# Float32 products in place of three half-precision ones, in the routers and experts of a two-layer graph and mixture-of-experts kernel

## The chip, the cores and the metric

One core of a Trainium2 chip. The time is device microseconds of one execution of the program; for the kernel before, the median of three executions.

## The reference

Two layers, each an attention over 128 graphs of 64 nodes and a mixture of experts over the 8192 tokens of 256 numbers. All is float32.

```python
x = x + gnn0(layernorm(x), adj)        # attention inside each graph, elu
x = x + moe0(layernorm(x))             # out = tokens + sum of 2 experts, gelu, hidden 256
x = x + gnn1(layernorm(x), adj)
x = x + moe1(layernorm(x))             # 2 of 8 experts, relu, hidden 512

logits = tokens @ router.T             # 8 experts; top 2, their softmax weights
h = act(tokens @ w1[e] + b1[e])        # for the chosen experts alone in the kernel
y = h @ w2[e] + b2[e]
```

## The kernel before, in words

`build` writes one program of five engine queues; semaphores order them. The loop over `L` in each engine's block runs the two layers one after the other: attention, router stage, routing tables, experts. Tokens lie in 64 tiles of 128.

**Half precision in three products.** Where a float32 product is wanted, the kernel before splits each factor in a half-precision high part and a half-precision remainder (the weights scaled by 64, `WSCALE`), and adds three products: high x high, low x high, high x low. The attention is not split: `project` (L781), `edges` (L788, L789) and `attend` (L809) multiply float32 directly, and `turn_x` (L768) transposes float32.

**Weights.** In the first layer SyncE brings each expert's two matrices to `stage_w`, and GpSimd's `cut_weights` (L570 to L574) scales and splits them into `WREG` beside the attention. In the second layer ScalarE's `high_part` (L1071, L1072) and GpSimd's `low_part` (L609) do so for the first four experts beside the attention. For the other four, whose place in `WREG` (`ring0`) serves as a buffer until the router stage is over, TensorE's `low_part` (L906, L907) makes the remainders beside the routing tables, and `ranks` (L912, L913) stands behind some of these on TensorE.

**Router stage.** For each pair of token tiles ScalarE normalises both tiles into `y32` (`normalise`, L1100), VectorE casts the pair to half precision (`cut_tokens`, L1433), GpSimd subtracts to get the remainder (L643), TensorE transposes eight half-precision blocks (`turn_tokens`, L839), VectorE (three pairs of four, L1437) or ScalarE (the fourth, L1152) copies them out of PSUM, and TensorE makes eight small products for the logits one pair later (`logits`, L852; 16 or 8 columns). SyncE stores the split tokens: in the first layer to `split_tokens`, from which the experts gather, in the second beside each token's row in `token_rows`. Most of the pairs run in a loop of eight pairs.

**Routing tables.** VectorE makes the slots: a slot is 256 tokens of one expert. The first layer has 64 such slots, the second two phases of 32 (first choice, second choice). Four more per phase are mixed, 128 tokens each of two experts. The expert's number is known only as a register value, so weights are addressed dynamically.

**Experts.** GpSimd gathers a slot's token rows by indirect DMA (L667, L678). On TensorE a slot is `output(s)`, `turn_over(s+3)`, `hidden(s+2)`: `turn_over` (L953) transposes eight half-precision blocks; VectorE's `copy_T` (L1717) takes them to `tT`; `hidden` (L970) multiplies first weights, held, by tokens of 256 columns, 12 instructions in the first layer and 24 in the second; ScalarE's `activate` (L1205) applies Gelu or Relu; VectorE's `cut_hidden` (L1723, L1725) splits the result; `output` (L984) multiplies it, held, by second weights of 256 columns, 12 or 24 instructions; VectorE's `copy_out` (L1735) adds the bias. In the first layer SyncE stores the slot. In the second `add_to_row` (L1748) adds it to the token's row; after the first phase SyncE stores the rows to `first_rows`, and in the second phase GpSimd gathers rows from there and scatters them to the output (L695). Most slots run in loops of four (first layer) or eight slots (second); the first and last of a phase are straight code.

Of the kernel before, what the change touches and what calls it, by code (L numbers as in the profile page):

```python
# [15 lines left out]
P = 128  # L16
GRAPHS = 128
NODES = 64
D = 256
# [21 lines left out]
TURNS = [(n - 2) // m for n, m in zip(BIG, TURN)]  # L41
# [9 lines left out]
WSCALE = 64.0  # L51
# [15 lines left out]
def build(nc, x_in, adj, W_gnn, a_gnn, router, gate_b, gate_bias, w1, b1, w2, b2, out):  # L67

    ctx = ExitStack()
    with ctx:  # L70
# [9 lines left out]
        single_layer = {"pool_diag": 0, "pool_rstd": 0, "mask_ready": 0, "scaled": 0, "act_diag": 1, "rstd_ready": 1, "high_ready": 1, "x_plus_y": 0,  # L80
                        "combined": 0, "gates_ready": 1, "row_done": 1, "low_mm": 1, "low_done": 1, "squares_done": 1, "mean_ready": 1, "var_ready": 0}


        table = nc.dram_tensor("split_tokens", (TOKENS, 2 * D), F16, kind="Internal").ap()
# [7 lines left out]
        WREG = sb("WREG", [P, E * 8 * HID[1]], F16)  # L92
        ident = sb("ident", [P, P])
        ident16 = sb("ident16", [P, P], F16)
        minus16 = sb("minus16", [P, P], F16)
# [20 lines left out]
        rt16 = sb("rt16", [P, 2 * KC * 2 * E], F16)  # L116
# [42 lines left out]
        stage_w = sb("stage_w", [P, 2048])  # L159
# [5 lines left out]

        ring0 = WREG[:, 4 * 8 * HID[1]:].bitcast(F32)

        y32, yT, y16 = ring0[:, 0:8 * D], ring0[:, 8 * D:12 * D].bitcast(F16), ring0[:, 16 * D:32 * D].bitcast(F16)
# [15 lines left out]
        gat = carve(SV * D, 0).bitcast(F16)  # L184
        tT = carve(2 * 2 * SLOT).bitcast(F16)
        hid = carve(2 * 4 * SLOT)
        hid_hi = carve(4 * SLOT).bitcast(F16)
        hid_lo = carve(4 * SLOT).bitcast(F16)
        o_sb = carve(SV * D)

        def token_row(k, start, n):
# [32 lines left out]
        tables_ready, mask_ready, pool_diag, pool_rstd, scaled, split_done, yl_ready = by_pool = [sem2(n) for n in (  # L224
            "tables_ready", "mask_ready", "pool_diag", "pool_rstd", "scaled", "split_done", "yl_ready")]

        xT_mm, Wh_mm, E_mm, PT_mm, H_mm, yT_mm, logit_mm, rank_mm, inv_mm, T_mm, h_mm, o_mm, low_mm = by_pe = [sem2(n) for n in (
            "xT_mm", "Wh_mm", "E_mm", "PT_mm", "H_mm", "yT_mm", "logit_mm", "rank_mm", "inv_mm", "T_mm", "h_mm", "o_mm", "low_mm")]

        (act_diag, exp_done, PT_ev, Wh_ev, elu_exp, xT_ev, y_ready, high_ready, e2_ready, h_act, x_plus_y, yT_act, low_done, squares_done) = by_act = [sem2(n) for n in (  # L230
            "act_diag", "exp_done", "PT_ev", "Wh_ev", "elu_exp", "xT_ev", "y_ready",
            "high_ready", "e2_ready", "h_act", "x_plus_y", "yT_act", "low_done", "squares_done")]

        (combined, var_ready, rstd_ready, sm_ready, norm_ready, relu_added, x_done, rs2_ready, hi_ready, yT_ev, gap_ready,
         msum_ready, gates_ready, hot_ready, slots_ready, T_ev, h_high, h_split, o_ev, row_done, mean_ready) = by_dve = [sem2(n) for n in (
            "combined", "var_ready", "rstd_ready", "sm_ready", "norm_ready", "relu_added", "x_done", "rs2_ready", "hi_ready",
            "yT_ev", "gap_ready", "msum_ready", "gates_ready", "hot_ready", "slots_ready", "T_ev", "h_high", "h_split", "o_ev", "row_done", "mean_ready")]
# [75 lines left out]

        def w1_at(L, e, hl, kc, fc):
            return cut(WREG, e + ((hl * KC + kc) * HID[L] + fc * P), P)

        def w2_at(L, e, hl, fc):
            return cut(WREG, e + (4 * HID[L] + (hl * (HID[L] // P) + fc) * D), D)

        def weight_parts(L, e, k):  # L320

            n = 2 * HID[L]
            return (stage_w[:, n * k:n * (k + 1)],) + tuple(cut(WREG, e * (4 * n) + (2 * k + h) * n, n) for h in range(2))

        slot_regs = {}
# [1476 lines left out]
```

## Time and profile before

| | us |
|---|---|
| three executions | 1400.82, 1407.22, 1410.7 |
| median | 1407.22 |
| the profiled execution | 1409.24 |
| its span on the core | 1407.4 |

| engine | busy us | share of the span |
|---|---|---|
| TensorE, matmuls (PE) | 1089.5 | 77% |
| TensorE, weight loads (PEld) | 894.1 | 64% |
| VectorE (DVE) | 969.7 | 69% |
| ScalarE (ACT) | 545.0 | 39% |
| GpSimd (POOL) | 697.1 | 50% |

Matmuls are pipelined: a row's duration for one instruction holds its way through the array, so the time that one takes from the next is read from a run of several, or from the chain of work that ended last. PEclk is the share of TensorE's full clock that was granted. The stages of the span are, in order: first attention to about 157 us, first router stage to 218, tables to 282, first experts to 520, second attention to 780, second router stage to 841, tables to 907, second experts to the end.

### The profile page before, as it was taken

How to read it: one execution, taken by the hardware profiler on the slowest of the kernel's cores; microseconds unless marked ns; L12 is line 12 of the kernel's file. 1: busy time of each engine (PE TensorE's matmuls, PEld its weight loads, DVE VectorE, ACT ScalarE, POOL GpSimd, SP SyncE). 2: the span in 40 equal slices, each digit the busy share in tenths (PEclk: the TensorE clock that was granted, in tenths of full speed). 3: DMA queues.
4: the chain of work that ended last, by engine and by line, in shares of the span. 5: the costliest groups of instructions: out<-in, count | busy, mean ns of one | idle time of the engine just before them, and what ended most of it. 6: DMA issues, size and time to landing. Idle time of an engine off the chain costs nothing.

```text
span 1407.4 us, 31672 instructions
## 1 busy us (share of the span) xinstructions
PE 1089.5 (77%) x9392; PEld 894.1 (64%) x9393; DVE 969.7 (69%) x1904; ACT 545.0 (39%) x1223; POOL 697.1 (50%) x752
## 2 busy tenths in 40 slices
PE   6999572479999962557777576589999997798995
PEld 5777461468888851345565462478889885577874
DVE  5888888847777752558898889656666655456664
ACT  3666475422222221556777674022222221122221
POOL 3577474155555527547671470242433126666752
PEclk9999755589999995779889769599999999889998
DMA  9311241045555543225452653565767434333430
GB/s 283 56 45 44 85 155 55 12 118 160 159 156 164 159 130 104 67 69 157 119 152 70 181 178 90 48 189 156 201 183 196 126 107 133 114 111 121 124 110 12
DMA packets 126096, 172.53 MB, mean 123 GB/s; under 512 B 35109, under 2 KB 94000, under 8 KB 125744
## 3 DMA queue, kind: packets, MB, share of 16 engines
q0 software_dynamic: 28288, 83.03, 21.7%
q1 hardware_dynamic: 89504, 88.22, 20.5%
q10 hardware_dynamic: 8208, 0.07, 1.0%
q8 instruction: 53, 0.87, 0.3%
q14 instruction: 43, 0.35, 0.1%
HBM read 100.87 MB, written 71.44 MB: 122 GB/s over the span
## 4 chain that ended last, share of the span: by engine, by line
PE 53%; issue 20%; DVE 11%; POOL 4%; ACT 4%; another core or an unknown queue 4%; DMA 1%; DVEq 1%; POOLq 0%; ACTq 0%; SPq 0%
PE bank L970 20%; PE bank L984 19%; PE bank L781 5%; PE bank L953 4%; POOL WREG L643 2%; DVE X L1306 1%; PE bank L809 1%; ACT b_bc L1043 1%; DVE arena L1653 1%; DVE stats L1296 1%; DVE arena L1654 1%; PE bank L799 1%; DVE arena L1658 1%; DVE X L1387 1%
## 5 line engine op out<-in xcount | busy, mean ns | idle before, releaser
L1205 ACT ACTIVATE arena<-bank,b1T 128x256 f32<-128x256 f32 (+1 forms) x464 | 176.0, 457 | 567.5 <-PE bank L970 346.3
L970 PE MATMUL bank<-arena,WREG 128*128 128x256 f16 (+1 forms) x2784 | 325.4, 270 | 18.6 <-issue 15.4
L984 PE MATMUL bank<-WREG,arena 128*128 x2544 | 309.1, 275 | 36.1 <-issue 30.1
L984 PEld LDWEIGHTS bank<-WREG,arena 128*128 128x128 f16 x2544 | 245.7, 98 | 81.3 <-issue 50.6
L970 PEld LDWEIGHTS bank<-arena,WREG 128*128 x2784 | 254.8, 100 | 60.5 <-issue 28.5
L1723 DVE CAST arena<-arena 128x1024 f16<-128x1024 f32 (+1 forms) x140 | 84.3, 602 | 204.6 <-ACT arena L1205 166.3
L667 POOL DMA_INDIRECT arena<-split_tokens,gather_row x136 | 129.7, 954 | 140.6 <-PE bank L953 60.5
L781 PE MATMUL bank<-wg_sb,arena 128*128 128x258 f32 x512 | 143.0, 428 | 46.8 <-ACT arena L1016 32.1
L595 POOL DMA_INDIRECT WREG<-expert_outputs,pos_both x128 | 127.3, 995 | 98.6 <-PE bank L768 37.7
L678 POOL DMA_INDIRECT X<-token_rows,gather_row x72 | 74.2, 1031 | 178.5 <-DMA first_rows<-X 85.6
L781 PEld LDWEIGHTS bank<-wg_sb,arena 128*128 128x128 f32 x512 | 104.1, 212 | 71.8 <-ACT arena L1016 36.3
L1725 DVE TENSOR_TENSOR arena<-arena 128x1024 f16<-128x1024 f32 (+1 forms) x140 | 135.3, 966 | 4.8
L1735 DVE SCALAR_TENSOR_TENSOR arena<-bank,b_bc 128x512 f32<-128x512 f32 (+1 forms) x152 | 97.1, 645 | 43.1 <-PE bank L984 27.6
L678 POOL DMA_INDIRECT X<-first_rows,gather_row x72 | 75.6, 1050 | 84.4 <-DMA first_rows<-X 45.4
L1717 DVE COPY arena<-bank 128x1024 f16<-128x1024 f16 x140 | 95.5, 683 | 24.8 <-issue 11.4
L695 POOL DMA_INDIRECT out<-X,scatter_row x72 | 81.7, 1135 | 55.9 <-DVE X L1748 37.0
L1027 ACT ACTIVATE arena<-bank,minus_one,cols 128x258 f32<-128x258 f32 x128 | 71.2, 565 | 72.0 <-remote 27.0
L643 POOL TENSOR_TENSOR WREG<-WREG 128x512 f16<-128x512 f32 x64 | 75.2, 1185 | 47.5 <-DVE WREG L1433 47.5
L809 PE MATMUL bank<-arena 128*128 128x256 f32 x256 | 71.1, 412 | 22.0 <-ACT arena L1057 14.6
L1306 DVE SCALAR_TENSOR_TENSOR X<-WREG,cols,X 128x256 f32<-128x256 f32 x128 | 66.1, 574 | 16.5 <-DMA WREG<-expert_outputs,pos_both 16.0
L809 PEld LDWEIGHTS bank<-arena 128*128 128x128 f32 x256 | 51.7, 207 | 39.9 <-issue 17.4
L839 PE MATMUL bank<-ident,WREG 128*128 128x128 f16 x512 | 61.4, 294 | 19.1 <-POOL WREG L643 18.5
(204 smaller groups left out, 1522.2 us busy)
## 6 DMA issues: line engine op xcount, KB each, us to landing
first_rows<-X SPq DMA_DIRECT2D x72, 257.0 KB
expert_outputs<-arena SPq DMA_DIRECT2D x68, 256.0 KB
X<-in_x SPq DMA_DIRECT2D x16, 512.0 KB
split_tokens<-WREG SPq DMA_DIRECT2D x16, 512.0 KB, 2.9
stage_w<-in_L_ffn_W SPq DMA_DIRECT2D x16, 512.0 KB
token_rows<-X SPq DMA_DIRECT2D x8, 1024.0 KB
token_rows<-WREG SPq DMA_DIRECT2D x16, 512.0 KB, 3.9
stage_w<-in_L_ffn_w SPq DMA_DIRECT2D x16, 256.0 KB, 2.7
```

Source lines behind the costliest of these rows:

```text
L595: nc.gpsimd.indirect_dma_start(out=ring0[:, o:o + D], out_offset=None, in_=yslots, in_offset=bass.IndirectOffsetOnAxis(ap=pos_i[k][:, t:t ...
L643: nc.gpsimd.tensor_tensor(y16_4[:, 2 * q:2 * q + 2, D:2 * D], y32_4[:, 2 * (q % 4):2 * (q % 4) + 2, :], y16_4[:, 2 * q:2 * q + 2, 0:D], AL ...
L667: nc.gpsimd.indirect_dma_start(out=gat[:, u * 512:(u + 1) * 512], out_offset=None, in_=table, in_offset=bass.IndirectOffsetOnAxis(ap=gathe ...
L678: nc.gpsimd.indirect_dma_start(out=token_row(ST * j + a, 0, ROW), out_offset=None, in_=first_rows if f else token_rows, in_offset=bass.Ind ...
L781: last = mm(Wh_bank(t), xT[:, b:b + P], wg(L, c, 0, WA), start=c == 0, stop=c == KC - 1)
L809: last = mm(bank[6 + q % 2][:, a * D:(a + 1) * D], probsT[:, j * P:(j + 1) * P], Wh[g % 2][:, j * WA:j * WA + D], start=True, stop=True)
L970: last = mm(hb, w1_at(L, ea, wh, kc, fc), tT[:, tb:tb + width], start=n == 0, stop=n == 3 * KC - 1)
L984: last = mm(ob[a], hsrc[:, h0:h0 + P], w2_at(L, e[a % len(e)], wh, fc), start=fc == 0 and n == 0, stop=fc == FC - 1 and n == 2)
L1205: ins = A(hid[:, h0:h0 + width], bank[2 + 2 * (u % 2) + fc // 2][:, b0:b0 + width], ACT.Gelu if L == 0 else ACT.Relu, bias=cut(b1T, ea * F ...
L1717: V.tensor_copy(tT[:, (u % 2) * 4 * SLOT:(u % 2 + 1) * 4 * SLOT], bank[u % 2][:].bitcast(F16)).then_inc(T_ev[L], 1)
L1725: tt(hid_lo[:, hb:hb + FC * SLOT], hid[:, hb:hb + FC * SLOT], hid_hi[:, hb:hb + FC * SLOT], ALU.subtract).then_inc(h_split[L], 1)
L1735: ins = stt(o_sb[:, o0:o0 + width].rearrange("p (a d) -> p a d", d=D), bank[6 + u % 2][:, a * width:(a + 1) * width].rearrange("p (a d) -> ...
```

## The change

Routers and experts of both layers multiply plain float32 factors once. Weights go by DMA directly to `WREG` as float32, unscaled, without staging; `cut_weights`, `high_part` and both `low_part`s are gone, and the second layer's last four experts are loaded after the token stores. The tokens are stored, gathered and transposed as float32: the same bytes, half as many transposes. In the router stage ScalarE normalises the even tile of a pair and VectorE the odd one; the cast and GpSimd's subtraction are gone. `cut_hidden` is gone, and `output` reads `hid` itself. ScalarE copies each slot's first weights (512 columns in the first layer, 1024 in the second) from `WREG`, dynamically addressed, to one of two fixed buffers, `w1_now`, two slots ahead of the activation it follows; `hidden` reads those.

```diff
-TURNS = [(n - 2) // m for n, m in zip(BIG, TURN)]
+TURNS = [(n - 4) // m for n, m in zip(BIG, TURN)]
...
-        WREG = sb("WREG", [P, E * 8 * HID[1]], F16)
+        WREG = sb("WREG", [P, E * 4 * HID[1]])
...
+        w1_now = [w1_spare, carve(TOPK * KC * HID[1])]
...
-                    sp.wait_ge(split_done[L], at(2 * e + k - 1))
-                    fetch_weights(e, k)
...
-                        cut_weights(g - 1, 0)
-                        cut_weights(g - 1, 1)
...
                 def turn_tokens(i, q):
-                    pe.wait_ge(yl_ready[L], at(i * 8 + q + 1))
+                    pe.wait_ge(y_ready[L], at(i * 8 + q + 1))
+                    pe.wait_ge(half_ready[L], at(i * 8 + q + 1))
                     yT_copied(pe, L, i, q - 2)
-                    for j in range(8):
-                        last = nc.tensor.transpose(bank[q % 2][:, j * (P // 2):(j + 1) * (P // 2)].bitcast(F16),
-                                                   y16[:, (8 * q + j) * P:(8 * q + j + 1) * P], ident16[:])
+                    for j in range(4):
+                        last = nc.tensor.transpose(bank[q % 2][:, j * P:(j + 1) * P], y32[:, (4 * q + j) * P:(4 * q + j + 1) * P], ident[:])
...
-                        for yh, kc in ((0, 0), (1, 0), (1, 1), (0, 1)):
-                            n = E if yh else 2 * E
...
+                        for kc in range(KC):
+                            b = ((q - 1) % 2 * 4 + 2 * a + kc) * P
+                            last = mm(cut(bank[2 + a], p * E, E), yT[:, b:b + P], rt_sb[:, (L * KC + kc) * E:(L * KC + kc + 1) * E],
+                                      start=kc == 0, stop=kc == KC - 1)
...
                 def hidden(s, u, e):
                     loop_wait(pe, T_ev[L], at(s + 1))
+                    loop_wait(pe, w1_copied[L], at(s + 1))
...
                             for kc in range(KC):
-                                for wh, yh in ((0, 0), (0, 1), (1, 0)):
-                                    tb = ((u % 2) * 4 + yh * KC + kc) * SLOT + a * width
-                                    last = mm(hb, w1_at(L, ea, wh, kc, fc), tT[:, tb:tb + width], start=n == 0, stop=n == 3 * KC - 1)
-                                    n += 1
+                                tb = ((u % 2) * KC + kc) * SLOT + a * width
+                                last = mm(hb, w1_at(L, u, a, kc, fc), tT[:, tb:tb + width], start=kc == 0, stop=kc == KC - 1)
...
-                            for n, (hsrc, wh) in enumerate(((hid_hi, 0), (hid_lo, 0), (hid_hi, 1))):
-                                h0 = hb + fc * SLOT + a * P
-                                last = mm(ob[a], hsrc[:, h0:h0 + P], w2_at(L, e[a % len(e)], wh, fc), start=fc == 0 and n == 0,
-                                          stop=fc == FC - 1 and n == 2)
+                            h0 = hb + fc * SLOT + a * P
+                            last = mm(ob[a], hid[:, h0:h0 + P], w2_at(L, e[a % len(e)], fc), start=fc == 0, stop=fc == FC - 1)
...
+                def copy_w1(u, e):
+                    for a, ea in enumerate(e):
+                        ins = A(w1_now[u % 2][:, 2 * F * a:2 * F * (a + 1)], cut(WREG, ea * (4 * F), 2 * F), ACT.Copy)
+                    ins.then_inc(w1_copied[L], 1)
...
                     if u + 2 < SLOTS[L]:
                         activate(s + 2, u + 2, es[2])
+                    if u + 4 < SLOTS[L]:
+                        copy_w1(u + 4, es[4])
...
-                    if u + 1 < SLOTS[L]:
-                        cut_hidden(s + 1, u + 1)
                     copy_out(s, u, i, es[0])
```

## Rows read from the trace of the kernel before

**Rows 1.** The page, chain that ended last by line, share of span

```profile
PE bank L970 20%; PE bank L984 19%; PE bank L781 5%; PE bank L953 4%; POOL WREG L643 2%; DVE X L1306 1%; PE bank L809 1%; ACT b_bc L1043 1%; DVE arena L1653 1%; DVE stats L1296 1%; DVE arena L1654 1%; PE bank L799 1%; DVE arena L1658 1%; DVE X L1387 1%
```

**Rows 2.** Stretch, length, busy of PE, PEld, DVE, ACT, POOL; clock, DMA share, GB/s

```profile
182.00:218.00 36.00, 31.36 (x401) 27.16 (x400) 31.93 (x45) 27.84 (x50) 29.40 (x26) 0.50 0.55 184
...
282.00:520.00 238.00, 218.17 (x2216) 191.07 (x2216) 165.07 (x276) 59.60 (x145) 124.72 (x131) 0.98 0.50 147
...
802.00:841.00 39.00, 31.54 (x432) 27.04 (x432) 32.54 (x46) 29.75 (x54) 31.22 (x27) 0.64 0.60 196
...
907.00:1142.00 235.00, 222.29 (x2173) 194.64 (x2174) 148.64 (x224) 60.39 (x164) 77.58 (x75) 0.97 0.59 165
1142.00:1398.00 256.00, 221.31 (x2046) 183.63 (x2043) 144.24 (x217) 57.28 (x156) 155.39 (x143) 0.95 0.37 110
```

**Rows 3.** Chain in a slot of the first layer: start us, us, what

```profile
355.63 1.31 PE bank L984 x12
...
357.39 1.31 PE bank L970 x12
...
361.76 0.73 issue
```

**Rows 4.** Chain in a slot of the second layer

```profile
1061.23 2.62 PE bank L970 x24
1063.86 2.62 PE bank L984 x24
1066.47 0.45 PE bank L953 x8
```

**Rows 5.** Float32 on TensorE, full clock: timeline, chain, one line's instructions (ns)

```profile
60.97 1.03 PE L809 MATMUL bank<-arena 128*128 128x256 f32 x4
...
85.44 0.44 PE bank L768 x4
...
L809 PEld LDWEIGHTS bank<-arena x40: 187/189/190, 105.6 to 143.0; 128*128 128x128 f32 x40
L809 PE MATMUL bank<-arena x40: 377/379/380, 105.8 to 143.2; 128*128 128x256 f32 x40
```

**Rows 6.** Chain in a mixed slot of the second layer

```profile
1113.18 3.08 PE bank L970 x48
```

**Rows 7.** ScalarE: groups of instructions, timeline, one line's instructions

```profile
L1205 ACT ACTIVATE arena<-bank,b1T 128x256 f32<-128x256 f32 x384 | 154.0, 473 | 519.5 <-PE bank L970 298.4 <-remote 103.1 <-issue 89.1
L1072 ACT ACTIVATE stage_w<-stage_w 128x1024 f32<-128x1024 f32 x8 | 8.4, 1048 | 0.0
...
585.69 1.28 ACT L1049 ACT_TABLE_LOAD   x1
...
L1016 ACT ACTIVATE arena<-bank x6: 574/578/597, 539.5 to 585.1; 128x512 f32<-128x512 f32 x6
```

**Rows 8.** First router stage: one line's instructions, then the timeline of one pair

```profile
L643 POOL TENSOR_TENSOR WREG<-WREG x27: 1151/1156/1272, 179.1 to 216.8; 128x512 f16<-128x512 f32 x27
...
187.56 1.03 PE L839 MATMUL bank<-ident,WREG 128*128 128x128 f16 x8
...
188.54 0.38 PE L852 MATMUL bank<-rt,WREG 128*128 128x16 f16 x8
```

**Rows 9.** Float32 weight loads at the low clock, timeline

```profile
148.77 0.34 PEld L789 LDWEIGHTS bank<-arena,ident 128*128 128x128 f32 x1 [0.52 <-issue]
...
156.39 1.78 PEld L799 LDWEIGHTS bank<-ident,arena 64*64 64x64 f32 x32 [4.72 <-DVE arena L1381]
```

**Rows 10.** Groups of instructions: weight splitting, and the row transfers of a slot

```profile
L609 POOL TENSOR_TENSOR WREG<-stage_w,WREG 128x1024 f16<-128x1024 f32 x8 | 17.0, 2132 | 37.4 <-ACT stage_w L1072 37.3
...
L906 PE MATMUL bank<-stage_w,ident 128*128 128x512 f32 x32 | 19.2, 686 | 10.5 <-ACT WREG L1172 9.2 <-ACT WREG L1184 1.2
...
L695 POOL DMA_INDIRECT out<-X,scatter_row x72 | 81.7, 1135 | 55.9 <-DVE X L1748 37.0 <-issue 18.9
L678 POOL DMA_INDIRECT X<-first_rows,gather_row x72 | 75.6, 1050 | 84.4 <-DMA first_rows<-X 45.4 <-issue 14.6 <-PE bank L953 10.4
```

More of the change, by code:

```diff
@@ L312, in rows, with w1_at, w2_at @@
             return a.rearrange("p (one m) -> p one m", one=1).to_broadcast([P, n, a.shape[1]])
[L314 to L323, printed above, removed]
+        def w1_at(L, u, a, kc, fc):
+            o = (a * KC + kc) * HID[L] + fc * P
+            return w1_now[u % 2][:, o:o + P]
+        def w2_at(L, e, fc):
+            return cut(WREG, e + (2 * HID[L] + fc * D), D)
         slot_regs = {}
@@ L667, in gather @@
                     nc.gpsimd.indirect_dma_start(
-                        out=gat[:, u * 512:(u + 1) * 512], out_offset=None, in_=table,
+                        out=gat[:, u * D:(u + 1) * D], out_offset=None, in_=table,
                         in_offset=bass.IndirectOffsetOnAxis(ap=gather_row[:, t:t + 1], axis=0)).then_inc(gathered[u // ST], 16)
@@ L895, in _ @@
                 pe.wait_ge(yT_act[L], at(TILES // 8))
-                def low_part(j):
-                    stage, hi, _ = weight_parts(1, E // 2 + j // 2, j % 2)
-                    pe.wait_ge(high_ready[1], at(E + 1 + j + 1))
-                    for h in range(2):
-                        half = slice(h * 512, (h + 1) * 512)
-                        if j:
-                            pe.wait_ge(low_done[1], at(2 * (j - 1) + h + 1))
-                        mm(bank[(5, 6)[h]][:], ident[:], stage[:, half], start=True, stop=False)
-                        mm(bank[(5, 6)[h]][:], minus16[:], hi[:, half], start=False, stop=True).then_inc(low_mm[1], 1)
                 def ranks(f, picks):
@@ L917, in _ @@
                 else:
-                    for j in range(2):
-                        low_part(j)
                     ranks(0, M1)
-                    low_part(2)
                     ranks(1, M2)
-                    for j in range(3, E):
-                        low_part(j)
-                    pe.wait_ge(low_done[1], at(2 * E))
                 for g in range(PAIRS // BATCH):
@@ L994, in slot @@
                         hidden(s + 2, u + 2, es[2])
-                pe.wait_ge(split_done[L], at(E if L else 2 * E))
+                for k in range(2):
+                    pe.wait_ge(weights_loaded[k][L], 16 * E)
                 pe.wait_ge(tables_made[L], at(2))
-                first = of_slots(pe, slot_block, L, phase(0, L, 2), 8 * F)
+                first = of_slots(pe, slot_block, L, phase(0, L, 2), 4 * F)
                 turn_over(0, 0, 0)
@@ L1188, in _ @@
+                for q in range(4, 7):
+                    normalise(0, q)
+                copy_yT(3)
+                normalise(0, 7)
+                act.wait_ge(rs2_ready[L], at(2))
+                with act.Fori(1, TILES // 16) as i:
+                    for q in range(8):
+                        if q % 4 == 3:
+                            copy_yT(i * 8 + q - 4)
+                        normalise(i, q)
+                copy_yT(TILES // 2 - 1)
                 act.wait_ge(gap_ready[L], at(1))
@@ L1219, in _ @@
                 act.wait_ge(tables_made[L], at(2))
-                first = of_slots(act, slot_expert, L, phase(0, L, 2), 1)
+                for k in range(2):
+                    act.wait_ge(weights_loaded[k][L], 16 * E)
+                first = of_slots(act, slot_expert, L, phase(0, L, 4), 1)
+                for s in range(2):
+                    copy_w1(s, first[s])
                 for s in range(2):
                     activate(s, s, first[s])
-                all_slots(act, L, slot_expert, 1, 2, slot)
+                    copy_w1(s + 2, first[s + 2])
+                all_slots(act, L, slot_expert, 1, 4, slot)
         @block.vector
```

227 lines of the change are left out of this document (68 added, 159 removed).

## The prediction

> **What bounds the kernel now.** I read the chain that ended last by line first, then the busy time by stage, then the chain inside one slot of either expert loop, then single instructions for prices. The chain's two longest entries are the expert matmuls of `hidden` (L970) and `output` (L984), 39% of the span between them [rows 1]. The stages agree: in the first layer's experts TensorE is busy 218 of 238 us, in the second layer's two phases 222 of 235 and 221 of 256, and no other engine comes near [rows 2]. Inside a slot nothing else appears at all. A slot of the first layer is 12 products in 1.31 us, 12 in 1.31 and the same eight transposes as in the second, 0.45, together 3.07 us, and once in four slots a gap of 0.73 us where the loop turns [rows 3, 4]. A slot of the second layer is 24 in 2.62, 24 in 2.62 and 0.45, together 5.69 [rows 4]. So in half of the span TensorE's own instructions set the pace, and what the change does to them decides. The router stages are different: there TensorE is busy 31 of 36 us, but so are VectorE and GpSimd, at a granted clock of 0.50 [rows 2].
>
> **Expert products.** Removed are, for each product of 128 x 128 weights with 256 columns, three half-precision instructions; added is one float32 product. The price of that one stands in the trace: `attend` (L809) makes two float32 products with 256 columns, and they are four instructions; their run lasts 1.03 us and one instruction 0.379, so one follows the other after (1.03 - 0.379)/3 = 0.217 us, and a product costs two of them, 0.434 us [rows 5]. Three half-precision instructions cost 3 x 0.109 = 0.327 [rows 4]. The float32 weight load of 0.189 us [rows 5] is shorter than the 0.217 and lies beside the matmul before it. Four float32 transposes hold the chain for 0.44 us at full clock, one instruction each, so 0.11 apart [rows 5]; four of them cost what eight half-precision ones do.
> First layer, 64 slots of one expert: 16 instructions x 0.217 = 3.47 in place of 2.62, so 64 x 0.85 = **+54.5 us**.
> Second layer, 64 such slots: 32 x 0.217 = 6.94 in place of 5.24, so 64 x 1.70 = **+109 us**.
> Twelve slots with two experts: `hidden` now has instructions of 128 columns; before, 48 took 3.08 us [rows 6]. No row shows a plain float32 product of 128 columns. From below it is the float32 transpose, 0.11 an instruction, from above the full load of 0.189 [rows 5]. I take the first, the same load and width: 32 x 0.11 = 3.5 (+0.4) and +0.85 for `output`, so 1.3 in each of eight slots; half of that, 0.65, in the four of the first layer; **+13 us** (upper end +39).
>
> **ScalarE's copies.** In each slot ScalarE copies 512 or 1024 columns of first weights. A copy of 1024 took 1.05 us, and four activations of the second layer at most 4 x 0.47 = 1.9 [rows 7], so 2.9 us beside a slot of 7.4; the first layer half of either beside 3.9. `copy_w1(s+4)` comes behind the activation of slot s+2 on ScalarE and is needed by `hidden(s+4)`, more than a slot later. Were a function table reloaded at every change between Gelu and Copy, it would be 1.28 us twice a slot, and the first layer's ScalarE would stand at about 4.1 us, level with TensorE. The trace excludes it: six copies ran from 539.5 to 585.1 us, after the Gelu stage, and the next load came only at 585.69 for Exp [rows 7]. Priced at nothing, under TensorE. VectorE loses the two cuts of `hid`, and what it keeps per slot is short of the slot as before: nothing.
>
> **Routers.** Per pair of token tiles the old loop takes (216.8 - 179.1)/26 = 1.45 us, GpSimd's subtraction (1.16) and the wait for VectorE's cast; TensorE's share is 1.03 for eight transposes and 0.38 for eight logit products [rows 8], both at the low one of the clock's two levels, 1.2 GHz (granted 0.50 [rows 2]). The cast and GpSimd's step go. TensorE gets four float32 transposes and four float32 products with 8 columns, which are eight instructions that consist of little but a float32 weight load. At the low level I give a float32 transpose twice its 0.11 [rows 5], 0.22, so four are 0.87. No row shows a float32 product so narrow. From below, 32 float32 loads of 64 x 64 went by in 1.78 us, 0.056 each, so 0.11 for 128 columns; from above a lone float32 load lasted 0.34 [rows 9]. The nearest row is the float32 transpose at 0.22, the same load with more columns behind it; half way between it and the 0.11 is 0.165, and 8 x 0.165 = 1.32. A pair then costs 2.19 us of TensorE alone, more than any other engine has in it (VectorE half a normalisation and three copies of four, about 1 us; ScalarE the like). About 27 pairs a layer lie in the part where nothing but this runs: 54 x 0.74 = **+40 us** (from 54 x 0.3 = +16, loads at 0.11, to 54 x 2.14 = +116, loads at 0.34; -8 if the clock were at its upper level, 2.4 GHz, there, which I doubt, as TensorE issued back to back for most of the old loop and it stayed at the lower).
>
> **What goes elsewhere.** Splitting the weights leaves: 17 us of GpSimd (L609) and two copies of 8.4 us of ScalarE in the second layer's attention, the sixteen `low_part` products with their 19 us of float32 TensorE work before the second routing [rows 7, 10]. In the attention loops the chain runs over VectorE, whose work stays; I give -6 us (0 to -17) there and -2 in the first layer. `ranks` no longer waits behind `low_part`, and the logits need two VectorE steps fewer: -4 us (0 to -8). The later loads of half the second layer's weights go out behind the token stores, eight of 512 KB, in the 66 us between the second token stage and the experts [rows 2], in which a rate like the 184 GB/s of the first token stage moves them in 23; nothing.
>
> **Waits that TensorE's longer slots cover.** TensorE is idle 20 + 13 + 35 us in the three expert stages [rows 2]. Loop turns, and code that arrives late, stay; waits for gathered rows shrink, as GpSimd's four row transfers of a slot (2 x 1.05 + 2 x 1.14 [rows 10], and gaps) come to about 5.6 us, level with the old slot and well under the new. I take -28 us of the 68 (bounds -5 and -55).
>
> **Sum.** 54.5 + 109 + 13 + 40 - 8 - 4 - 28 = +176 us. The profiled execution took 1409.2 us (span 1407.4); the median of the runs is 1407.2, two less. 1409 + 176 = **1585 us**, 12.5% slower.
>
> **Rivals.**
> *Narrow products are cheap.* If a float32 weight load costs no more than 0.11 us, the router stages give +16 in place of +40, and if the clock rises there, -8: 1537 to 1561. For it: the 64 x 64 rows; against: the lone load of 0.34 [rows 9]. The Trainium skill, "TensorE: Matmul & The Clock Gate", section "LDWEIGHTS (loading the stationary operand)", has a load last its columns over 1.2 GHz, by my estimate 107 ns for 128; by that the time would be this rival's upper end.
> *Narrow products are dear.* Loads at 0.34 in the routers and at 0.189 in the mixed slots: +76 and +26, so about 1687. For it: the durations of single loads; against: the 64 x 64 loads follow each other faster than that [rows 9].
> *Faster: a float32 product costs one instruction here.* Then a slot of the second layer is 16 x 0.217 + 0.44 = 3.9 us, GpSimd's 5.6 binds its second phase, and the first phase saves 32 x 1.8 = 57, the first layer 35 (down to the 2.5 us of its two gathers), the routers still lose 20: about 1330. It decides below 0.32 us a product: 1536 products are moved, and 0.327 is what they cost now. Against it stands every plain float32 line: two instructions a product [rows 5].
> *Waits cover more.* If all 68 us of idle went, 40 more than I took, 1545; against it, loop turns are not waits for data.
>
> **Chances.** Forecast 60% (1560 to 1640, its own bounds on stalls and attention), cheap 17%, dear 15%, waits cover more 4%, faster 3%, near no change 1%. Leaving out what lies under 1540 and over 1650 drops about 2 in 10, so the range is 1540 to 1650. A measurement of this kernel tells about 1% from no change: faster by more 3%, within 1%, slower by more 96%.
>
> **What the profile of the changed kernel would show.** The chain inside a slot still TensorE alone, 16 + 16 instructions in about 3.5 + 3.5 us in the second layer and half in the first; the four transposes 0.44. The router loop at 2.2 us a pair, TensorE without idle time and a clock of 0.5; a clock of 1.0 or a pair of 1.5 us is the cheap rival. ScalarE's copies at 1.05 us without table loads between; were they what TensorE waits for, the copies' price is wrong. Less idle time of TensorE in the second layer's second phase. It is wrong as a whole if expert instructions follow each other faster than 0.2 us.

## The result and the profile after

| | kernel before | changed kernel |
|---|---|---|
| median us | 1407.52 (1400.82 to 1410.7, 10 runs) | 1592.33 (1584.75 to 1594.61, 10 runs) |
| ratio, 95% interval | 1 | 1.1306 (1.1283 to 1.133) |
| span of the profiled execution | 1407.4 | 1593.3 |

The change costs 185 us; the forecast was 1585, 7 us less. The sum came out right by luck: two of its terms were wrong by about 50 us each and cancelled. The trace shows it when the span is cut where the same work begins in both kernels: the first and last token transpose of a router stage, the first and last product of `output` in an expert stage (what stands ahead of the first `output` counts to the tables), and between the two phases of the second layer the start of one `output`. Times are us of the two profiled executions.

| stage | before | after | difference | forecast |
|---|---|---|---|---|
| first attention | 163.2 | 160.4 | -2.8 | -2 |
| token stages (routers), both layers | 55.5 + 55.0 | 80.8 + 82.1 | +52.4 | +40 |
| routing tables, both layers | 70.3 + 77.7 | 70.0 + 78.3 | +0.3 | -4 |
| experts of the first layer | 228.8 | 266.4 | +37.6 | |
| experts of the second, both phases | 224.6 + 252.7 | 264.9 + 268.6 | +56.2 | |
| all experts | 706.1 | 799.9 | +93.8 | +148.5 (54.5 + 109 + 13 - 28) |
| second attention | 267.4 | 309.3 | **+41.9** | **-6** |
| end | 12.3 | 12.4 | +0.1 | |
| sum | 1407.4 | 1593.2 | +185.8 | +176 |

`hidden` is now L903 (before L970), `output` L915 (L984), `turn_over` L887 (L953), the token transposes of the router L795 (L839) and its products L805 (L852). From the page of the changed kernel, the chain that ended last by engine and by line, and two groups of instructions:

```profile
PE 67%; DVE 10%; issue 9%; another core or an unknown queue 6%; ACT 4%; POOL 3%; DMA 2%; DVEq 0%; SPq 0%; POOLq 0%; ACTq 0%
PE bank L903 22%; PE bank L915 21%; PE bank L736 6%; PE bank L805 6%; PE bank L887 4%; PE bank L795 3%; PE bank L764 2%; DVE arena L1552 1%; ACT b_bc L974 1%; DVE stats L1198 1%; POOL X L633 1%; ACT b_bc L966 1%; PE bank L723 1%; DVE X L1289 1%
...
L805 PEld LDWEIGHTS bank<-rt_sb,w_spare 128*128 128x128 f32 x512 | 114.1, 326 | 13.1 <-DVE w_spare L1336 13.1
L805 PE MATMUL bank<-rt_sb,w_spare 128*128 128x8 f32 x512 | 108.4, 341 | 11.1 <-DVE w_spare L1336 11.1
```

The two expert lines hold 43% of the chain where they held 39% [rows 1], and the router's products are new among its long entries with 6%. "Another core or an unknown queue", the profile's name for a wait whose end it can't attribute, has 6% where the kernel before had 4%. The stages of the changed kernel by window (columns as in [rows 2]), first and second experts, the first token stage, the second attention:

```profile
311.00:578.00 267.00, 263.94 (x1366) 231.98 (x1364) 85.40 (x135) 93.07 (x211) 120.87 (x128) 0.99 0.44 128
1047.00:1312.00 265.00, 265.00 (x1362) 235.14 (x1361) 78.52 (x148) 96.72 (x200) 69.45 (x72) 1.00 0.50 143
1312.00:1581.00 269.00, 261.43 (x1318) 228.85 (x1317) 74.59 (x141) 92.11 (x193) 140.03 (x141) 0.99 0.35 103
177.00:242.00 65.00, 65.00 (x320) 65.00 (x319) 22.34 (x46) 15.32 (x30) 0.00 (x0) 0.50 0.34 113
...
577.00:887.00 310.00, 178.51 (x798) 127.67 (x797) 167.70 (x499) 136.51 (x353) 128.13 (x130) 0.73 0.33 92
```

In the expert stages TensorE now idles 3, 0 and 8 us, where it idled 20, 13 and 35 [rows 2]. In the token stage it is busy in 65 of 65 us at a granted clock of 0.50, the lower level, and nothing else is near. The chain inside one slot of either layer, one mixed slot and one router pair:

```profile
403.46 1.73 PE bank L915 x8
405.19 0.44 PE bank L887 x4
405.62 1.73 PE bank L903 x8
...
1201.74 3.45 PE bank L915 x16
1205.19 0.44 PE bank L887 x4
1205.63 3.46 PE bank L903 x16
...
1279.20 3.57 PE bank L903 x32
...
201.48 0.95 PE bank L795 x4
202.43 1.51 PE bank L805 x8
```

An instruction with 256 columns takes 0.216 us (1.73 / 8), as forecast from [rows 5]; a slot is 3.90 and 7.35 us (forecast 3.91 and 7.38), and the 0.73 us at the loop turn of [rows 3] is gone. A mixed slot's `hidden` takes 3.57 in 32 instructions, 0.11 each, the bound that was chosen. A router pair follows the other after 2.45 us, not 2.19.

### Where the second attention loses 42 us

There the chain's longest pieces are waits that it can't name: 15.26, 12.94 and 7.28 us among them. Each ends with ScalarE's `copy_probs` (L988, in the kernel before L1057), which waits for `turn_probs` (L754), TensorE's transposes of the probabilities. All five rows of that wait in the first five of eight groups, then the first of them in the timeline of all engines:

```profile
667.63 1.19 ACT L988 ACTIVATE arena<-bank 64x512 f32<-64x512 f32 x2 [15.28 <-remote]
704.30 1.19 ACT L988 ACTIVATE arena<-bank 64x512 f32<-64x512 f32 x2 [12.39 <-remote]
741.36 1.19 ACT L988 ACTIVATE arena<-bank 64x512 f32<-64x512 f32 x2 [6.73 <-remote]
778.60 1.19 ACT L988 ACTIVATE arena<-bank 64x512 f32<-64x512 f32 x2 [5.98 <-remote]
816.06 1.19 ACT L988 ACTIVATE arena<-bank 64x512 f32<-64x512 f32 x2 [8.85 <-remote]
...
644.63 1.15 POOL L571 DMA_INDIRECT WREG<-expert_outputs,pos_both  x1 [7.89 <-PE bank L723]
...
651.62 1.15 PE L754 MATMUL bank<-ident,arena 64*64 64x64 f32 x32
...
664.13 0.95 POOL L571 DMA_INDIRECT WREG<-expert_outputs,pos_both  x1 [0.30 <-issue]
```

All 32 transposes are recorded by 652.8, yet ScalarE learns of them at 667.6. In between GpSimd issues gathers of the experts' outputs (`gather_outputs`), one each 1.25 us, 16 in a row from 644.6 to 665.1, and TensorE's next records come apart, with idle time that the profile puts to nothing. The trace's semaphore events tell which side is late: the increment by which the last transpose reports itself done is recorded at 667.60, 14.8 us after that transpose, where in the last two groups, without gathers beside them, it takes 0.03 us (864.04 to 864.07). The increments of two matmuls that ended at 654.5 and 656.9 are recorded with it, at 667.66 and 667.72. So the increments come late, and ScalarE starts as soon as its own is there. In all five groups the copy comes 1.7 to 2.8 us after such a run ends (in the fourth, 1.6 us without a gather came when the transposes were not yet through). The kernel before, by the timelines of GpSimd and of ScalarE:

```profile
631.52 0.95 POOL L595 DMA_INDIRECT WREG<-expert_outputs,pos_both  x1 [0.30 <-issue]
632.48 2.14 POOL L609 TENSOR_TENSOR WREG<-stage_w,WREG 128x1024 f16<-128x1024 f32 x1
634.78 0.97 POOL L595 DMA_INDIRECT WREG<-expert_outputs,pos_both  x1 [0.16 <-issue]
...
607.91 1.19 ACT L1057 ACTIVATE arena<-bank 64x512 f32<-64x512 f32 x2 [13.48 <-remote]
634.17 1.18 ACT L1057 ACTIVATE arena<-bank 64x512 f32<-64x512 f32 x2
```

There `low_part` (L609) stood between the gathers of one group and the next, from the fourth group on. A run is the second half of one group's gathers and the first half of the next, so the subtraction of 2.14 us cut runs of 16 into two of 8, and the copy of 634.17 falls into its time. One run of 16 was left, across the start of the fourth group (584.8 to 605.2), and it has the same wait, 13.48. The theory is therefore: an unbroken run of gathers holds up the hand-overs between engines, and the removed subtraction was, besides its own work, the pause in that run. The rival: SyncE's new order of its transfers (tokens before weights) in the same stage.

### The profile page after: what moved, and what is told of

The parts are those of the page before. It is cut to its first block, busy times and chain, and to the rows that moved or that the text cites. A ratio compares the mean times of both kernels' runs of the same rounds, so it can differ in the third digit from the quotient of the medians.

```text
span 1593.3 us, 23510 instructions
## 1 busy us (share of the span) xinstructions
PE 1312.7 (82%) x6752; PEld 1123.6 (71%) x6753; DVE 714.7 (45%) x1617; ACT 588.7 (37%) x1270; POOL 528.5 (33%) x630
## 4 chain that ended last, share of the span: by engine, by line
PE 67%; DVE 10%; issue 9%; another core or an unknown queue 6%; ACT 4%; POOL 3%; DMA 2%; DVEq 0%; SPq 0%; POOLq 0%; ACTq 0%
PE bank L903 22%; PE bank L915 21%; PE bank L736 6%; PE bank L805 6%; PE bank L887 4%; PE bank L795 3%; PE bank L764 2%; DVE arena L1552 1%; ACT b_bc L974 1%; DVE stats L1198 1%; POOL X L633 1%; ACT b_bc L966 1%; PE bank L723 1%; DVE X L1289 1%
## 5 line engine op out<-in xcount | busy, mean ns | idle before, releaser
L915 PE MATMUL bank<-WREG,arena 128*128 x1696 | 389.9, 380 | 0.0
L915 PEld LDWEIGHTS bank<-WREG,arena 128*128 128x128 f32 x1696 | 322.0, 191 | 44.3 <-issue 0.7
L622 POOL DMA_INDIRECT arena<-normal_tokens,gather_row x136 | 128.7, 946 | 279.0 <-DVE gather_row L1593 149.5
L903 PE MATMUL bank<-arena,w_spare 128*128 128x256 f32 (+1 forms) x928 | 202.7, 370 | 3.3 <-DVE arena L1616 1.7
L903 PE MATMUL bank<-arena 128*128 128x256 f32 (+1 forms) x928 | 197.9, 364 | 4.5 <-DVE arena L1616 3.7
L903 PEld LDWEIGHTS bank<-arena,w_spare 128*128 128x128 f32 x928 | 163.7, 195 | 23.4 <-issue 3.0
L903 PEld LDWEIGHTS bank<-arena 128*128 128x128 f32 x928 | 160.4, 192 | 22.9 <-DVE arena L1616 4.4
L805 PEld LDWEIGHTS bank<-rt_sb,w_spare 128*128 128x128 f32 x512 | 114.1, 326 | 13.1 <-DVE w_spare L1336 13.1
L805 PE MATMUL bank<-rt_sb,w_spare 128*128 128x8 f32 x512 | 108.4, 341 | 11.1 <-DVE w_spare L1336 11.1
L1616 DVE COPY arena<-bank 128x512 f32<-128x512 f32 x140 | 95.4, 683 | 26.8 <-PE bank L887 16.7
```

Source lines behind the costliest of these rows:

```text
L622: nc.gpsimd.indirect_dma_start(out=gat[:, u * D:(u + 1) * D], out_offset=None, in_=table, in_offset=bass.IndirectOffsetOnAxis(ap=gather_ro ...
L805: last = mm(cut(bank[2 + a], p * E, E), yT[:, b:b + P], rt_sb[:, (L * KC + kc) * E:(L * KC + kc + 1) * E], start=kc == 0, stop=kc == KC - 1)
L903: last = mm(hb, w1_at(L, u, a, kc, fc), tT[:, tb:tb + width], start=kc == 0, stop=kc == KC - 1)
L915: last = mm(ob[a], hid[:, h0:h0 + P], w2_at(L, e[a % len(e)], fc), start=fc == 0, stop=fc == FC - 1)
L1616: V.tensor_copy(tT[:, (u % 2) * KC * SLOT:(u % 2 + 1) * KC * SLOT], bank[u % 2][:]).then_inc(T_ev[L], 1)
```

## The experiments

Each ratio is to the kernel before on the same chip, beside the run (e1 to e4, e5 to e8, e9 and e10, e11 and e12 share one each); the chips differ by a per cent (medians of before 1392.0, 1392.1, 1407.4 and 1402.9). e3, e5 and e8, whose traces keep the changed kernel's waits and slots, stand at 1.138 to 1.141 on two chips, the changed kernel itself at 1.131 on its own; that per cent is not explained.

| run | median us | ratio, 95% interval |
|---|---|---|
| e1_paced | 1534.76 | 1.1045 (1.0998 to 1.1093) |
| e2_gap | 1540.38 | 1.1127 (1.1063 to 1.119) |
| e3_old_sync | 1585.91 | 1.141 (1.1363 to 1.1458) |
| e4_before_paced | 1380.0 | 0.9924 (0.9891 to 0.9957) |
| e5_copies_twice | 1584.97 | 1.1383 (1.1364 to 1.1402) |
| e6_logits_twice | 1692.16 | 1.2172 (1.2149 to 1.2194) |
| e7_half_hidden | 1426.27 | 1.0257 (1.024 to 1.0274) |
| e8_narrow_gathers | 1583.97 | 1.1388 (1.1357 to 1.1419) |
| e9_before_gaps8 | 1400.72 | 0.9959 (0.993 to 0.9987) |
| e10_before_gaps4 | 1409.53 | 1.0011 (0.9983 to 1.004) |
| e11_before_gaps_all | 1405.98 | 1.0009 (0.9983 to 1.0034) |
| e12_after_gaps_all | 1541.31 | 1.0957 (1.092 to 1.0995) |

**e1: break the runs by a wait.** In the changed kernel's `gather_outputs`:

```diff
+                    if g >= 3:
+                        pool.wait_ge(PT_ev[1], at(g - 2))
                     for t in range(g * GT, (g + 1) * GT):
```

> The changed kernel, with one wait more on GpSimd: from the fourth group of token tiles on, the gathers of a group in the second attention start only when ScalarE has copied the probabilities of the group three before, so a run of 16 gathers breaks in two of 8. In the changed kernel ScalarE's copy of the probabilities waits 15.1, 12.3, 5.9, 5.9 and 8.8 us in the first five groups, 48 us in all, and each time until a run of 16 gathers ends. Theory (the uninterrupted run of gathers holds TensorE up; the subtraction that the change took from GpSimd had broken the runs in two): those waits fall to 1 to 2 us each, the periods of groups 0 to 4 from 37 to 25 to 28 us, and the time to about 1550 (1543 to 1560). Rival (SyncE's new order of its transfers of tokens and weights makes the waits): no change, 1592 within 5.

**e2: break them by a pause.** In the same place, no wait on another engine:

```diff
+                    if g >= 3:
+                        for k in range(8):
+                            nc.gpsimd.memset(pause[:], 0.0).then_inc(paused, 1)
+                            pool.wait_ge(paused, 8 * (g - 3) + k + 1)
```

> The changed kernel, with eight memsets of 128 x 256 on GpSimd between the gathers of one group and the next from the fourth group on (about the 2.3 us that the removed subtraction took there), and no wait on another engine. Theory (any pause between the runs of 8 lets TensorE go on): the same as with the wait, about 1550 (1543 to 1562), and ScalarE's copy of the probabilities starts within 2 us of the pause. Rival (the removed subtraction mattered by its wait for ScalarE, not by its place among the gathers): little change, above 1575. Rival (SyncE's order): 1592 within 5.

**e3: SyncE's old order.**

```diff
-                        store_x(g)
                         if g == 0:
                             sp.wait_ge(o_mm[0], at(SLOTS[0]))
                         load_weights(g // 2, g % 2)
+                        if g:
+                            store_x(g - 1)
+                if L == 1:
+                    store_x(GROUPS - 1)
```

> The changed kernel, with SyncE's order in the second attention as before the change: each half of an expert's weights first, then the tokens of the group before. GpSimd's gathers stay in runs of 16. Theory (runs of gathers): no change, 1592 within 6, the waits of ScalarE's copy of the probabilities still end when the runs end. Rival (SyncE's order): the waits go and the time falls by 30 to 48, to 1544 to 1562.

**e4: the same wait in the kernel before**, for its one run of 16 (`if g == 3`).

> The kernel before, with the wait on GpSimd for the fourth group alone: its one run of 16 gathers (584.8 to 605.2 us) breaks in two of 8. Theory (runs of gathers): ScalarE's wait of 12.9 us for the first group's probabilities falls to 1 to 3, the time by 8 to 12, to about 1397, faster than both kernels. Rival (that wait has another cause, as the start of the stage): no change, 1407 within 3.

The four ran on one chip. Both ways of breaking the runs take some 50 us from the time that the old order of SyncE leaves (1534.8 and 1540.4 against 1585.9), a little more than the theory asked for. The second attention takes 257.5 us in e1 and 304.7 in e3; the kernel before took 267.4. In e1 the first two copies still wait 3.9 and 4.5 us, where 1 to 2 were expected, and in e2 the first 3.9: each until a run of eight gathers ends, so a shorter run holds up for a shorter time. SyncE's order is worth nothing that the trace shows: in e3 the copies still wait 9.5 to 13.8 us in the same five groups. The pause of e2 in the timeline of all engines:

```profile
652.82 0.94 POOL L577 DMA_INDIRECT WREG<-expert_outputs,pos_both  x1 [0.30 <-issue]
653.75 2.92 POOL L570 MEMSET pause<- 128x256 f32 x8
654.93 1.19 ACT L994 ACTIVATE arena<-bank 64x512 f32<-64x512 f32 x2 [3.89 <-remote]
```

ScalarE goes on 1.2 us after the last gather of the run of 8, inside the pause: it was the place of the removed subtraction among the gathers that mattered, not its wait for ScalarE. The increment itself comes there at 654.91. In e4 the first copy starts 1.52 us after TensorE is done (13.48 before), and the kernel before gains 0.8%, the version that beats both.

**e8: is it the gathers' traffic?** Rows a quarter as long, as many gathers:

```diff
-                                out=ring0[:, o:o + D], out_offset=None, in_=yslots,
+                                out=ring0[:, o:o + D // 4], out_offset=None, in_=yslots.rearrange("r (f c) -> (r f) c", f=4),
```

VectorE then adds each of these quarter rows four times over, so the sums differ.

> The changed kernel, with each gathered row of the second attention a quarter as long (64 of 256 columns, each then used four times over, so the sums differ): as many gathers and rows, a quarter of the bytes, runs of 16 as before. Theory A (what holds the other engines up is that GpSimd issues gathers back to back): a gather still takes about 1.25 us, ScalarE's copy of the probabilities still starts only after the run, and the time stays within 10 of 1592. Theory B (the gathers' traffic holds them up): the waits of 5.9 to 15.1 us shrink to under 3, the time falls by 30 to 50.

The group of gathers on GpSimd (busy us, mean ns), then the copies of the first three groups in the timeline:

```profile
L571 POOL DMA_INDIRECT WREG<-expert_outputs,pos_both x128 | 125.5, 981 | 149.7 <-PE bank L723 85.6 <-issue 36.6 <-DMA expert_outputs<-arena 25.8
```

```profile
661.40 1.19 ACT L988 ACTIVATE arena<-bank 64x512 f32<-64x512 f32 x2 [10.15 <-remote]
700.37 1.20 ACT L988 ACTIVATE arena<-bank 64x512 f32<-64x512 f32 x2 [12.94 <-remote]
736.69 1.20 ACT L988 ACTIVATE arena<-bank 64x512 f32<-64x512 f32 x2 [10.87 <-remote]
```

A quarter of the bytes changes neither a gather's time on GpSimd (981 ns; 976 in the changed kernel) nor the waits (10.2 to 12.9 us), nor the time. So it is not the bytes. Each gather still moves 128 rows, so e8 does not tell GpSimd's issuing from the number of row transfers. In the first group the copy came 2.6 us before the run's end, in the others 2.4 to 2.6 after it.

**e9 to e12: the opening run.** The second attention begins with 32 gathers in a row. The timeline of VectorE in e4, where that run is as in the kernel before:

```profile
542.78 0.08 DVE L1308 DVE_READ_ACCUMULATOR X<-WREG,cols,X 128x1 f32 x1
550.98 0.17 DVE L1316 TENSOR_SCALAR cols<-cols 128x4 f32<-128x4 f32 x1 [8.11 <-remote]
```

VectorE waits 8.1 us there for a semaphore that only its own instructions raise, the last of them just before. So a hand-over from an engine to itself is held up too. e9 and e10 put a pause like that of e2 (memsets half as wide) after every eighth and every fourth of these gathers in the kernel before, with the wait of e4; this is e9, and e10 has 2 in the place of its 4:

```diff
+                        if 0 < t <= 2 * GT and t % 4 == 0:
+                            for k in range(8):
+                                nc.gpsimd.memset(pause[:], 0.0).then_inc(paused, 1)
+                                pool.wait_ge(paused, 8 * (t // 4 - 1) + k + 1)
```

> The kernel before, with the wait of the earlier run (it breaks the one run of 16 gathers) and, in the 32 gathers that open the second attention, a pause of eight small memsets on GpSimd after every eighth gather. Theory (an unbroken run of gathers holds up the hand-overs between all engines): in the kernel before, VectorE waited 8.1 us there for its own sum that was long done, and ScalarE 9 to 10 us twice; those waits fall to 1 to 3 us, each pause costs the gathers about 1.7 us, and the time falls by 5 to 15 below the run with the wait alone, to 0.980 to 0.989 of the kernel before. Rival (only the runs beside the probabilities matter): 0.992, as with the wait alone, or a little more for the pauses.

> As the run before this one, with a pause after every fourth of the 32 gathers. Theory: if the hold-up builds up over a run, shorter runs leave still less of it, but seven pauses cost 12 us of GpSimd against 5; 0.980 to 0.990 of the kernel before, within 5 us of the other. Rival: the pauses only delay the last rows, 0.995 or more.

e11 carries the pauses on through the third group (`0 < t < 3 * GT`); e12 is the same in the changed kernel, with e1's wait.

> The kernel before with both: the wait for the fourth group and a pause after every eighth gather of the first three groups, so that no run of 16 or 32 is left (the run with pauses in the first 32 alone had grown a new one of 16, in which ScalarE waited 3.0, 5.9 and 2.5 us). Theory: that run breaks too, the copy of the first probabilities comes 5 to 8 us earlier, 0.985 to 0.992 of the kernel before. Rival (the pauses cost the last rows what the hand-overs gain): 0.993 to 0.999, no better than the wait alone.

> The changed kernel with the same, its wait for every group from the fourth on. Theory: its second attention is as free of hold-ups as that of the run before this one, so the ratio of the two is what the change of arithmetic costs by itself: experts 93 and routers 50 us, some 10 back for the removed splitting, so 1.09 to 1.105 of the kernel before, within 8 us of the run with the wait alone (1.1045).

The hand-overs of the opening run came free and the time did not follow: 0.996, 1.001 and 1.001 of the kernel before, where the wait of e4 alone gave 0.992 (the intervals of e9 and e4 overlap). In e9 VectorE's wait of 8.1 us is gone, but the 32 gathers end at 567.8, 45.8 us after they began, not 40.3, and the next 16 ran unbroken (573.5 to 593.7), with ScalarE waiting again. In e11 that run is cut too, and the next one is of 24 (585.1 to 615.2). Its first two copies:

```profile
585.07 1.18 ACT L1065 ACTIVATE arena<-bank 64x512 f32<-64x512 f32 x2
631.14 1.19 ACT L1065 ACTIVATE arena<-bank 64x512 f32<-64x512 f32 x2 [5.93 <-remote]
```

Counted from the first gather of the stage, the first copy comes after 64 us (e4: 73), the second after 110 (e4: 98). The theory of the hold-up stands, that of a gain from the opening run fell: GpSimd has to issue all of the gathers anyway, and a pause delays those that come after it. e12 (1.0957) lies in its expected range, but 0.009 under e1 (1.1045), some 12 us where 8 were allowed. e12 over e11, 1541.31 / 1405.98 = 1.096, is what the change costs when both kernels have the same pauses; each has one run of 24 gathers left.

**e5: twice the copies.**

```diff
-                        ins = A(w1_now[u % 2][:, 2 * F * a:2 * F * (a + 1)], cut(WREG, ea * (4 * F), 2 * F), ACT.Copy)
+                        ins = A(w1_now[u % 2][:, n * a:n * (a + 1)], cut(WREG, ea * (4 * F), n), ACT.Copy)
```

with n = 4 * F in slots of one expert.

> The changed kernel, with ScalarE's copy of an expert's first weights made twice as wide in every slot of one expert (the second weights go along, into a part of the buffer that nothing reads there): 1024 columns in place of 512 in the first layer, 2048 in place of 1024 in the second. Theory (the copies lie beside TensorE's products): slots stay at 3.89 and 7.35 us, the time within 6 of the changed kernel's. Rival (the copies set part of the slot): 64 slots longer by about 0.4 and 64 by about 0.85 us, up to 80 us in all.

The copy in ScalarE's timeline, and the chain of a slot:

```profile
1199.39 1.93 ACT L1110 ACTIVATE w_spare<-WREG 128x2048 f32 x1
...
1201.69 3.46 PE bank L903 x16
1205.14 3.45 PE bank L915 x16
1208.60 0.44 PE bank L887 x4
```

The copy takes 1.93 us in place of 1.07 and the slot stays 7.35 (3.46 + 3.45 + 0.44); the time is that of e3 and e8, which leave the copies alone. They cost nothing.

**e6: the router's products twice.**

```diff
-                        for kc in range(KC):
+                        for n in range(2 * KC):
+                            kc = n % KC
...
-                                      start=kc == 0, stop=kc == KC - 1)
+                                      start=n == 0, stop=n == 2 * KC - 1)
```

> The changed kernel, with each product of the routers issued twice into the same sum, so the logits are twice as large and the gates differ: four float32 products with 8 columns (eight instructions) more in each pair of token tiles, 64 pairs. It prices the narrow float32 product where the router runs. The prediction's 0.165 us an instruction: the pair goes from 2.45 to 3.77 us, 54 pairs alone +71. If the measured pair of 2.45 is 0.87 of transposes and eight even instructions, 0.198 each: pair 4.03, +85. The rival of cheap loads, 0.11 each: pair 3.33, +48. The rival of dear ones, 0.34: pair 5.2, +147.

```profile
243.36 0.95 PE bank L795 x4
244.31 3.21 PE bank L806 x16
```

That is one pair in the chain: 4.16 us, 1.71 more for eight more instructions, 0.214 each. The time rose by 107 us over e5 and e8, which is 64 pairs x 1.71 = 109. Cheap loads (pair 3.33) and dear ones (5.2) are both excluded; the prediction's 0.165 was too low.

**e7: shorter slots of the same float32 instructions.** Half of `hidden`'s products are left out.

```diff
-                            for kc in range(KC):
+                            for kc in range(1):
...
-                                last = mm(hb, w1_at(L, u, a, kc, fc), tT[:, tb:tb + width], start=kc == 0, stop=kc == KC - 1)
+                                last = mm(hb, w1_at(L, u, a, kc, fc), tT[:, tb:tb + width], start=True, stop=True)
```

> The changed kernel, with one of the two products summed into each part of the hidden layer left out in both layers: 4 instructions fewer in a slot of the first layer, 8 in one of the second, so TensorE's own work in a slot is about 3.1 and 5.8 us, near what it was before the change (3.07 and 5.69). The instructions that are left are the same float32 ones. Theory A (the waits that vanished with the change, some 83 us over the three expert stages, are other engines' and transfers' time, covered by TensorE's longer slot): they come back, slots of the second phase wait for rows, a loop turn costs about 0.8 us again, and the time is 1465 to 1510. Theory B (the slower float32 instructions themselves keep TensorE's queue full, whatever the slot's length): loop turns stay free, slots are 3.1 and 5.8 us throughout, and the time is about 1430 (1415 to 1445).

The three expert stages by window, then the chain in the first layer and one wait of the second phase:

```profile
309.00:522.00 213.00, 206.13 (x1083) 180.06 (x1084) 85.52 (x135) 92.85 (x211) 121.24 (x128) 0.99 0.54 161
980.00:1183.00 203.00, 202.98 (x1043) 179.66 (x1043) 78.35 (x148) 96.78 (x200) 69.30 (x72) 1.00 0.65 186
1183.00:1409.00 226.00, 210.95 (x1012) 179.33 (x1010) 74.63 (x142) 92.36 (x193) 140.78 (x141) 0.95 0.41 123
```

```profile
402.97 0.86 PE bank L903 x4
403.83 1.73 PE bank L915 x8
405.56 0.44 PE bank L887 x4
...
1343.30 7.14 another core or an unknown queue
```

Slots are 3.03 and 5.62 us, shorter than before the change (3.07 and 5.69), and the loop turns stay free; the first layer idles 7 us and the first phase none. Only in the second phase do waits come back, 15 us of idle TensorE where the changed kernel has 8 and the kernel before 35. 1426 is what theory B gave. So the vanished waits were mostly not other engines' time hidden by a longer slot.

For the loop turn the traces show more. There TensorE's queue loads from a table into registers where the weights of the next slots lie (`slot_block`, L335, in the changed kernel L327). The load and the next `output` at a turn of the first layer, in the kernel before and in the changed one:

```profile
L335 PEldq TENSOR_LOAD <-slot_block x1: 827/827/827, 361.1 to 361.1; - x1
362.50 1.48 PE L984 MATMUL bank<-WREG,arena 128*128 x12 [0.73 <-issue]
...
L327 PEldq TENSOR_LOAD <-slot_block x1: 826/826/826, 408.1 to 408.1; - x1
411.08 1.89 PE L915 MATMUL bank<-WREG,arena 128*128 x8
```

The load takes 0.83 us in both, and `output`'s first address instruction comes 1.33 us after its start in both. But the kernel before begins it only 0.4 us before the start of the last product ahead of the turn, the changed kernel 2.7 us before, e7 mostly 2.0. So the turn's work did not go: it lies under products that are already queued.

## Why the prediction was right and wrong

- **Expert products, right.** 0.217 us an instruction was measured at 0.216, slots of 3.91 and 7.38 at 3.90 and 7.35, and the mixed slots' instructions with 128 columns at the lower bound that was taken (0.11).
- **ScalarE's copies, right.** Priced at nothing under TensorE; e5 doubles them for nothing, and the chain of a slot is TensorE alone.
- **Routers, mechanism right, size short.** TensorE alone sets the pair, at the lower level of the clock, as said. The term that was mis-sized is the narrow product: 8 x 0.165 = 1.32 forecast, 1.51 measured in place, 0.214 an instruction in e6. With the transposes at 0.95 (0.87 forecast) 54 pairs cost 54 instead of 40, and both stages together +52. The rival of cheap products (1537 to 1561) fell. The Trainium skill's "TensorE: Matmul & The Clock Gate", section "LDWEIGHTS (loading the stationary operand)", has a load of 128 columns last 107 ns by my estimate; the trace differs, with 326 ns on average for a load of L805, most of them at a granted clock of 0.50 as in the first token stage, and 189 ns for a float32 load at the full clock [rows 5]; the measurement decides.
- **Waits that TensorE's longer slots cover, wrong: -28 forecast, about -77.** Counted as stage less slots x length (allowing for mixed slots and the last output's tail), the kernel before had some 22 + 18 + 49 us of such time in the three stages, the changed kernel 4 + 0 + 8. The step took 68 us of idle time from the busy shares and kept loop turns and late code as fixed. They went nearly whole, and e7 shows that slot length is not why for most of it: with slots as short as before, 8 + 0 + 26 us, so 22 of the 77 came back, 18 of them in the second phase. What failed by the trace is "loop turns stay": thirteen turns of 0.73 us are some 10 of the first layer's 18 us, and they vanish because TensorE's queue is further ahead of its products. What the changed kernel and e7 share against before is fewer and longer instructions a slot (20 and 16 against 32 in the first layer), and fewer address instructions in TensorE's queue (2 a slot against 12, as `hidden` now reads fixed buffers). Which of the three puts the queue ahead was not tried, and why the rest of the waits went stays open. The rival "waits cover more" (1545) had the size, not the reason, and too small a chance.
- **What goes elsewhere, wrong: -6 forecast for the second attention, +42.** The step counted `low_part`'s 17 us of GpSimd as work saved and asked what that work delayed; it did not ask what it kept apart in GpSimd's queue. e1 and e2 put a break back in its place and recover some 50 us, e3 excludes the other candidate. With the break, the stage is 10 us under the kernel before, within the forecast's own bounds (0 to -17), part of that because the first run of 16 is gone too.
- **Tables, wrong by 4.** `ranks` no longer waits behind `low_part`, but the stages came out at +0.3 together; no run shows why.

The two wrong terms, 49 us too little credit for waits and 48 too little for the second attention, cancel; the routers' 12 and the tables' 4, less some 5 in the slots, are the 10 us between the forecast +176 and the measured +186.

## What to carry to other kernels

An instruction that is taken out of a queue may have been a break between its neighbours: look up what then runs back to back, and whether the trace already holds one such place (here the single run of 16 gathers, with its wait of 13.5 us). When TensorE's instructions become fewer and slower, price the steady slot by the instruction and take all time of the stage beyond steady slots as what may vanish, not only a part of it. A float32 product of 8 columns, at the lower clock, cost per instruction what one of 256 columns did at the upper (0.214 and 0.216 us): price a narrow router by its instructions.

## What the runs showed of the hardware that was not expected

- While GpSimd issued 16 gathers back to back (1.25 us each), semaphore hand-overs between other engines arrived up to 15 us late, one from VectorE to itself 8.1 us late, and TensorE's records came apart. The increment itself is recorded late, several of them within 0.12 us of each other (667.60 to 667.72). A pause of 2.9 us after eight gathers was enough: ScalarE went on 1.2 us into it. It does not hang on the bytes (e8). Which part of the chip holds them up, whether the number of rows matters, and how long a run may be before it begins, stays open; in e1 a copy still waited 3.9 us for a run of eight.
- The 0.73 us at a loop turn of TensorE is no constant of the loop: it is absent with float32 products, in slots of 3.90 us and of 3.03 alike, though the turn's register load takes 0.83 us in both kernels. It shows when TensorE's queue is only 0.4 us ahead of its products, and not when it is 2.7 us ahead.
